# The second attention in tiles of 128 rows, with two probability buffers and 64-row rotary products

**Profile.** The page is one execution under the profiler, slowest core; times in us unless marked ns, Lnnn a source line. Parts: engine busy times, 40 slices in busy tenths (PEclk is TensorE's granted clock), DMA queues, the critical chain, the costliest instruction groups (busy, mean ns, idle before and its releaser), DMA issues.

```text
span 1107.4 us, 15356 instructions
## 1 busy us (share of the span) xinstructions
PE 817.5 (74%) x5378; PEld 565.9 (51%) x5378; DVE 662.8 (60%) x1758; ACT 380.0 (34%) x923; POOL 309.2 (28%) x375
## 2 busy tenths in 40 slices
PE   7998899977988839776788798898875443256570
PEld 5675455556776728664455454554442122245560
DVE  2563776644666664344659789798867886722221
ACT  2342334330111202210566666677744331111110
POOL 1401000002221106326232333142221222047763
PEclk9799999997998859996889899999985565568885
DMA  9300000000000065973100000000009200224446
GB/s 338 107 1 1 0 1 1 1 1 1 1 1 1 29 204 184 293 233 125 47 1 10 1 2 11 2 1 1 2 2 422 86 1 0 76 65 78 81 78 142
DMA packets 30856, 72.87 MB, mean 66 GB/s; under 512 B 6806, under 2 KB 17751, under 8 KB 29404
## 3 DMA queue, kind: packets, MB, share of 16 engines
q1 hardware_dynamic: 22332, 56.67, 14.4%
q0 software_dynamic: 8448, 15.21, 7.0%
HBM read 57.69 MB, written 14.17 MB: 65 GB/s over the span
## 4 chain that ended last, share of the span: by engine, by line
PE 47%; DVE 23%; issue 15%; POOL 6%; ACT 6%; DMA 4%; SPq 0%; DVEq 0%; POOLq 0%; ACTq 0%
PE psum L1370 5%; DVE attn_region L2046 4%; PE psum L1820 3%; PE psum L709 3%; PE psum L1088 3%; PE psum L1863 2%; PE psum L1060 2%; PE psum L1846 2%; PE psum L1069 2%; POOL scratch L1768 2%; PE psum L1379 2%; PE psum L1072 2%; PE psum L740 2%; PE psum L362 2%; ACT attn_region L1974 1%
## 5 line engine op out<-in xcount | busy, mean ns | idle before, releaser
L1974 ACT ACTIVATE attn_region<-attn_region 128x256 f32<-128x256 f32 x256 | 126.8, 497 | 35.3 <-DVE attn_region L2051 35.1
L1863 PE MATMUL psum<-ident,attn_region 128*128 128x128 f32 x640 | 107.7, 293 | 19.4 <-DVE scratch L2064 12.1
L2046 DVE CUSTOM_DVE_ANT_0 attn_region<-psum,attn_region 128x256 f32<-128x256 f32 x256 | 93.0, 419 | 36.6 <-PE psum L1846 30.9
L1863 PEld LDWEIGHTS psum<-ident,attn_region 128*128 128x128 f32 x640 | 69.8, 145 | 73.5 <-issue 60.6
L1420 DVE SCALAR_TENSOR_TENSOR scratch<-scratch,psum 128x256 f32<-128x256 f32 x36 | 15.2, 422 | 128.1 <-ACT scratch L1407 128.1
L201 POOL TENSOR_TENSOR ln_rstd<-ln_mv,minus_half 128x2 f32<-128x2 f32 x20 | 14.3, 715 | 249.6 <-DVE ln_mv L185 249.5
L709 PE MATMUL psum<-ffn_region,xT 128*128 128x512 f32 x128 | 61.8, 621 | 0.0
L2064 DVE COPY scratch<-psum 128x512 f32<-128x512 f32 x80 | 55.0, 688 | 8.1 <-PE psum L1863 7.6
L2773 POOL DMA_INDIRECT l_sums<-ffn_region,scratch x32 | 50.6, 1581 | 25.7 <-DVE ffn_region L2898 17.5
L1768 POOL TENSOR_TENSOR scratch<-attn_region 128x512 f32<-128x512 f32 x16 | 20.4, 1272 | 132.9 <-ACT attn_region L1977 131.7
L1884 PE MATMUL psum<-scratch,attn_region 128*32 128x128 f32 x1024 | 55.5, 289 | 0.9 <-ACT scratch L1990 0.9
(11 more groups left out here) (381 smaller groups left out, 1892.3 us busy)
## 6 DMA issues: line engine op xcount, KB each, us to landing
ffn_region<-in_f_experts_dram SPq DMA_DIRECT2D x33, 384.0 KB, 4.7
attn_region<-in_f_experts_dram SPq DMA_DIRECT2D x4, 3072.0 KB, 20.9
l_expert_rows<-prob SPq DMA_DIRECT2D x16, 256.0 KB, 4.5
ffn_region<-in_f_w_dram SPq DMA_DIRECT2D x1, 2048.0 KB, 11.3
attn_region<-in_l_wo_dram SPq DMA_DIRECT2D x1, 2048.0 KB, 19.6
attn_region<-in_l_w_dram SPq DMA_DIRECT2D x1, 1536.0 KB, 6.3
ffn_region<-in_f_gate_dram SPq DMA_DIRECT2D x1, 1408.0 KB, 6.2
attn_region<-in_l_w_dram SPq DMA_DIRECT2D x4, 256.0 KB, 4.6
```

The source lines that it names most:

```text
L1863: ins = pe.transpose(l2_pt_ps[n % 2][:, t * P:(t + 1) * P], l2_prob[:, u % 2, t, g * P:(g + 1) * P], ident[:, :])
L1974: ins = act.activation(ps, ps, ACT.Exp, bias=l2_neg[:, u % 2, r, g:g + 1], accum_out=l2_sum[:, j, h:h + 1])
L2046: st.mark(dve.tensor_tensor_reduce(out=l2_prob[:, u % 2, g, r * S:(r + 1) * S], in0=l2_sc[g][:, r * S:(r + 1) * S], in1=l2_mask[:, b % 2, ...
```

**Old kernel.**

- median of 3 runs: 1109.04 us (1108.37 to 1109.69)
- the profiled execution's own time: 1109.23 us
- its span in the profile: 1107.4 us
- PE busy: 817.5 us, 74%
- DVE busy: 662.8 us, 60%
- ACT busy: 380.0 us, 34%
- POOL busy: 309.2 us, 28%

**Computes.**

```python
x = x + jnp.tanh(g_ffn[0]) * _L0_ffn_ref(_layernorm(x, axis=-1), ...)
x = x + jnp.tanh(g_xattn[1]) * _L1_xattn_ref(_layernorm(x, axis=-1), ...)
x = x + jnp.tanh(g_ffn[1]) * _L1_ffn_ref(_layernorm(x, axis=-1), ...)
# _L1_xattn_ref: 16 heads of 128, rotary part of 64, 64 keys a batch
q_c = q @ W_dq
q_nope = (q_c @ W_uq).reshape(b, lq, H, HD).transpose(0, 2, 1, 3)
q_rope = _rope((q_c @ W_qr).reshape(b, lq, H, R).transpose(0, 2, 1, 3), lq)
scores = (einsum('bhqd,bkhd->bhqk', q_nope, k_nope) + einsum('bhqr,bkr->bhqk', q_rope, k_rope)) * scale
scores = jnp.where(good[:, None, :, :], scores, NEG)
attn = jax.nn.softmax(scores, axis=-1)
out = jnp.einsum('bhqk,bkhd->bqhd', attn, v).reshape(b, lq, H * HD)
return out @ W_o
```

**Modification.** The stage's programs are written by tile n (0 to 7) in place of batch and half. The probabilities alternate between `prob` and a part of the feed-forward's region, so a mask waits for the transposes of two tiles before. Scores of tile n + 1 are asked for ahead of the transposes of tile n, and rotary groups of tile n + 2 stand between. The first batch's layer norm, turn, compression and first rotary group, and the second batch's layer norm, are put into the last two tiles of the feed-forward ahead. The rotary scores are products of 64 rows, one head each (half the partitions, 64 columns): even heads go to one bank, odd heads to the other, in turns, and the mask puts the heads back in order. Some buffers of this stage and of the next feed-forward move to other places in the scratch region. The cut diff leaves removed lines out where the kernel above has them.

```diff
...
                 turn_kept(t, 0)
                 if t + 1 < NT:
                     up(t + 1, 1)
+                else:
+                    l1_compress(pe, 0)
                 turn_kept(t, 1)
...
                 keys_of(t)
                 if t + 2 < NT:
                     gate(t + 2)
+                elif t + 1 < NT:
+                    turn_first_queries()
+                else:
+                    l1_rotary(pe, 0, 0)
                 values_of(t)
...
                     if t % TB == 0 and t + TB < NT:
                         normalise(t // TB + 1)
+                    if t == NT - 2:
+                        l1_normalise(dve, st, 0)
                     if t % TB and t:
                         add(t - 1)
...
                 else:
                     add(t - 1)
+                    l1_normalise(dve, st, 1)
...
+            rotated(0)
+            rotated(1)
+            for n in range(NT):
+                i = n // TB
+                if n + 2 < NT:
+                    rotated(n + 2)
+                if n % TB:
+                    ln_gpsimd(pool, LN_F[i])
+                elif i + 2 < B:
+                    ln_gpsimd(pool, LN_A[i + 2])
...
+        def l1_rotary(pe, n, k):
+
+            j = n % TB
+            if k == 0:
+                pe.wait_ge(s_qc_out, n // TB + 1)
+            pe.wait_ge(s_qrot, 4 * n + k + 1)
+            if n == 0 and k == 1:
+                pe.wait_ge(s_vals_out, H1 // 2)
+            for a in range(2):
+                for e in range(2):
+                    h = 2 * (2 * k + e)
+                    ins = pe.matmul(qr_ps[k % 2][:, (2 * a + e) * P:(2 * a + e + 1) * P], l1_qr[:, a, h * R1:(h + 2) * R1],
+                                    qcT[:, j * P:(j + 1) * P], start=True, stop=True)
+            ins.then_inc(s_qr, 1)
...
+            def scores(n):
+                i, j = n // TB, n % TB
+                if n == 0:
+                    pe.wait_ge(s_krdiag, 3 + B)
+                pe.wait_ge(s_qrT, 4 * n + 6)
+                pe.wait_ge(s_masked, n + 1)
+                pairs = l1_keys[:, i, :, :].rearrange("p (g a) k -> p a g k", a=2)
                 for a in range(2):
...
+                    pe.matmul(sc1_ps[:, a * BANK:(a + 1) * BANK], qcT[:, j * P:(j + 1) * P], pairs[:, a, :, :], start=True, stop=False)
+                for g in range(H1 // 2):
+                    for a in range(2):
+                        rows = slice(R1 * a, R1 * a + R1)
+                        ins = pe.matmul(sc1_ps[:, a * BANK + g * SK:a * BANK + (g + 1) * SK], qrT[rows, g, j * P:(j + 1) * P],
+                                        krdiag[rows, i, a, :], start=False, stop=(g == H1 // 2 - 1))
                 ins.then_inc(s_score, 1)
...
+            rotary(0, (1, 2, 3))
+            turn(1)
+            rotary(1, (0, 1))
+            scores(0)
+            rotary(1, (2, 3))
+            for n in range(NT):
+                i = n // TB
+                if n + 1 < NT:
+                    scores(n + 1)
+                if n % TB == 0:
+                    if i + 1 < B:
+                        l1_compress(pe, i + 1)
+                    turn_probs(n)
+                    rotary(n + 2, range(4))
+                    if i:
+                        pe.wait_ge(s_qc_out, min(i + 2, B))
+                        turn_rows(i - 1)
+                else:
+                    rotary(n + 2, (0, 1))
+                    if i + 2 < B:
+                        turn(i + 2)
+                    turn_probs(n)
+                    rotary(n + 2, (2, 3))
+                    if i:
+                        pe.wait_ge(s_res, n + 2 * NT + 1)
+                        logits(i - 1)
+                weigh(n)
...
+            exponential(0)
+            for n in range(NT):
+                i = n // TB
+                if n % TB == 0 and i + 1 < B:
+                    l1_compressed(act, i + 1)
+                if n % TB and i + 2 < B:
+                    turn_evac(act, turns, xT)
+                turned_out(n)
+                if n + 1 < NT:
+                    exponential(n + 1)
+                if n % TB == 0 and i:
+                    rows_turned(i - 1)
...
+            def mask(n):
+                dve.wait_ge(s_score, n + NT + 2)
+                dve.wait_ge(s_ptT, n + NT)
+                dve.tensor_tensor(l1_prob[n % 2].rearrange("p (g a k) -> p a g k", a=2, k=SK),
+                                  sc1_ps.rearrange("p (a g k) -> p a g k", a=2, k=SK),
+                                  unseen[:, n:n + 1, :].unsqueeze(1).to_broadcast([P, 2, H1 // 2, SK]), ALU.add).then_inc(s_masked, 1)
+
...
             for k in range(4):
...
+                multiply(0, k)
+            for k in range(2):
+                multiply(1, k)
+            mask(0)
+            maxima(0)
+            subtract(0)
+            for k in range(2, 4):
+                multiply(1, k)
+            divide(0)
+            for n in range(NT):
+                i = n // TB
+                if n + 1 < NT:
+                    mask(n + 1)
+                    if n % TB:
+                        multiply(n + 2, 0)
+                    maxima(n + 1)
+                    if n % TB:
+                        multiply(n + 2, 1)
+                    subtract(n + 1)
+                    for k in range(2 if n % TB else 0, 4):
+                        multiply(n + 2, k)
+                    divide(n + 1)
+                add(n)
+                if n % TB:
+                    dve.wait_ge(s_res, 2 * NT + n + 2)
+                    ln_moments(dve, st, i)
+                    rows_scaled(i)
+                elif i + 2 < B:
+                    l1_normalise(dve, st, i + 2)
...
```

More of the change, by code:

```diff
@@ L202, in ln_gpsimd, with turn_batch @@
                                ALU.pow).then_inc(s_ln_rstd, 1)
-        def turn_batch(pe, turns, src):
+        def turn_batch(pe, turns, src, turn=turn):
             pe.wait_ge(s_turn_out, turns.now())
@@ L212, in turn_batch, with turn_evac @@
             turns.k += 1
-        def turn_evac(act, turns, dst):
+        def turn_evac(act, turns, dst, ps=bank(0)):
             act.wait_ge(s_turned, turns.now() + 1)
-            act.activation(flat(dst[:, :, :]), bank(0), ACT.Copy).then_inc(s_turn_out, 1)
+            act.activation(flat(dst[:, :, :]), ps, ACT.Copy).then_inc(s_turn_out, 1)
             turns.k += 1
@@ L627, in flamingo @@
         l1_wo = attn_region.take([P, H1, D])
+        qcT = attn_region.take([QC1, S])
         kv_h = scratch.take([P, 4, 2, CT])
@@ L704, in l0_ffn_gpsimd @@
                 ln_gpsimd(pool, b + B)
+            for b in range(2):
+                ln_gpsimd(pool, LN_A[b])
         def l0_ffn_tensor(pe, turns):
@@ L747, in turn, with turn_first_queries @@
                 turn_batch(pe, turns, xn)
+            def turn_first_queries():
+                pe.wait_ge(s_ln_norm, LN_A[0] + 1)
+                pe.wait_ge(s_hid, NT + 1)
+                turn_batch(pe, turns, xn, bank(4).rearrange("p (c s) -> p c s", c=C))
+                assert turns.now() == TURNS_A[0]
             def compress_context():
@@ L865, in l0_ffn_scalar @@
                     heads_out(t)
+                if t == NT - 1:
+                    l1_compressed(act, 0)
                 if t % TB == 0 and t + TB < NT:
@@ L870, in l0_ffn_scalar @@
                 keys_out(t)
+                if t == NT - 2:
+                    turn_evac(act, turns, xT, bank(4))
                 values_out(t)
@@ L952, in flamingo @@
         scratch.restart()
+        qrT = scratch.take([P, H1 // 2, S])
+        qrot = scratch.take([P, 2, 2, 2 * P])
         xn_all1 = scratch.take([P, NT, D])
         xT_all1 = scratch.take([P, C, T])
-        qcT = scratch.take([QC1, S])
-        qrot = scratch.take([P, 2, 2, 2 * P])
-        qrT = scratch.take([P, H1 // 2, S])
+        l1_prob = [prob[:, :], ffn_region.tensor[:, 0:H1 * SK]]
         scratch.at = scratch.tensor.shape[1] - F1_WORDS
@@ L991, in l1_attn_gpsimd, with rotated @@
                 pool.sem_inc(signal, start)
-            def rotated(i, j):
-                pool.wait_ge(s_score, i * TB + (NT + j))
+            def rotated(n):
+                j = n % TB
+                pool.wait_ge(s_score, n + NT)
                 for k in range(4):
-                    pool.wait_ge(s_qrot, i * 8 + (4 * j + k + 3))
+                    pool.wait_ge(s_qrot, 4 * n + k + 3)
                     pool.tensor_tensor(qrT[:, 2 * k:2 * k + 2, j * P:(j + 1) * P],
@@ L1016, in flamingo, with l1_compress, l1_compressed, l1_normalise @@
         qr_ps = [bank(5), bank(6)]
-        qc_ps = bank(0)[0:QC1, 0:S]
+        qc_ps = [bank(3 if b == 0 else 0)[0:QC1, 0:S] for b in range(B)]
+        def l1_compress(pe, b):
+            pe.wait_ge(s_turn_out, TURNS_A[b])
+            for c in range(C):
+                ins = pe.matmul(qc_ps[b], l1_dq[:, c, :], xT[:, c, :], start=(c == 0), stop=(c == C - 1))
+            ins.then_inc(s_qc, 1)
+        def l1_compressed(act, b):
+            act.wait_ge(s_qc, b + 1)
```

(146 more changed lines are left out.)

**Outcome.** Run time went down by 2.8%.

The changed kernel took 1076.12 us, the median of four runs (1073.53 to 1081.17), beside 1108.70 us for the kernel before (1103.59 to 1109.69): a ratio of 0.9721 with a 95% interval of 0.9674 to 0.9767.

The account below looks back on a forecast made before the run. The prediction took TensorE as nearly the bound of the second attention's steady part; 9.5 us from six tiles, 9.5 us at the entry and 2 us at the end made 21 us, forecasting 1088 us, range 1078 to 1099 us.

Parts of the forecast that it names:

- the floor of a tile: Second attention's steady tiles: each falls from 16.1 us to about TensorE's records, 14.5 us; six tiles save some 9.5 us.
- a softmax that owns the only buffer: Second attention's steady part: TensorE, waiting in order for the softmax holding the only probability buffer, idles 5 us per batch.
- The end of the stage: From the second attention's last scores to its last logits: the chain stays serial, counted as a 2 us gain.
- The entry: Start of the second attention: work moved into the feed-forward's end brings second tile's scores some 11 us earlier, 9.5 us counted.
- The 1.5 us allowed for a longer feed-forward: End of the feed-forward: the moved layer norm delays its last tile by about 1.5 us, taken off the 11 us.
- the lower of the two prices: 64-row rotary products: cost stays near 1.8 us per tile if row halves load side by side; otherwise about 1.4 us more.
- The strongest way to end slower: Products load serially (8 x 1.4 us), feed-forward delayed 3 us, VectorE becomes the bound: 1123 us; chance of slower 0.05.

**Why the prediction was right in direction and too small.**

**The main cause.** With the new order of the programs and the second probability buffer together, TensorE hardly waits between tiles, and its clock stays up: from the second tile's scores to the eighth's its idle time fell from 11.5 to 1.5 us and its records by 6.3 us, so that six tiles take 80.2 us in place of 96.5. Other profiles agree: 79.0 us with the products of 128 rows put back and 81.4 us with the work that had been moved into the feed-forward put back, and 94.8 us in the old order with the second buffer. Neither half does it: the second buffer in the old order gave a ratio of 0.998 to the kernel before (no difference), the new order with one buffer 1.0085 (a little slower), both together 0.9721. The order puts scores and rotary groups of later tiles in front of each point where TensorE waited; the buffer lets VectorE start the next mask, and after it the rotary multiplications that free TensorE's banks, without waiting for the transposes of the tile before. With one buffer, TensorE waits 5.4 us a batch for these banks.

**The step that failed: the floor of a tile.** The prediction took TensorE's records of a tile before, 14.5 us, as what a tile could fall to, and got 9.5 us for six tiles; they gave 16.3 us. Those records were no floor. The 29.03 us that it read for two tiles held matmuls at a lowered clock (0.93 over the six tiles; 0.95 in the stretch it used), and the stretch was somewhat longer than two tiles, with 177 records in place of 169; over the six tiles the records of one were 14.2 us (84.94 / 6). After the change a tile takes 13.4 us, with 13.1 us of records (78.65 / 6) at a granted clock of 0.99. The clock is what moved them: with the products of 128 rows put back, the six tiles have nearly as many records as before (502 and 507), and these took 75.7 us at a clock of 1.00 in place of 84.9 at 0.93. Signs of it were in the trace of before: after a wait of 2.60 us the turn of a batch took 1.08 us and the transposes behind it 1.91 us, where they took 0.63 and 1.04 us in the batch ahead. Idle time was priced once, as the wait, and not a second time, as slower work after it.

**That the clock follows the waits was tried, not only read.** In the new order with one buffer the six tiles took 109.9 us at a mean clock of 0.86; with the same waits filled by useless products they took 96.2 us at 0.99, and the kernel's ratio to the one before fell from 1.0085 to 0.9914. The Trainium skill describes such a clock in "TensorE: Matmul & The Clock Gate", Part 1: the clock has two levels, and "the default state is throttled, and activity releases the throttle"; this case's traces agree, 0.50 (1.2 GHz) over 3.5 us right after a wait of 2.57 us and 1.00 (2.4 GHz) over two filled tiles. Slow products do not follow every wait, though: before the change, a turn and its transposes ran at 1.00 right behind a wait of 2.95 us. And in the kernel before, filling the waits shortened the six tiles in its profile to 92.4 us without a measurable change of the time (ratio 0.9995, 0.996 to 1.0031), so what the clock is worth to the whole kernel is shown for the new order only.

**What was waited for, as the prediction put it, was wrong.** It said that the program waits for a softmax that owns the only buffer. In the old order TensorE's waits over six tiles were 5.5 us for the next batch's normalised rows and 4.8 us for rotated queries, and both stayed when the second buffer was given to it alone. The softmax comes in only through VectorE's order: it normalises these rows right behind its division of a tile's probabilities. The buffer matters only once the order has taken these waits away.

**The end of the stage: 6.5 us in place of 2, but only in this pair of profiles.** From the eighth scores to the last logits 26.9 us became 20.4. The clock is 4.0 us of it. In the two profiles:

```profile
381.80:385.30 3.50, 3.43 (x17) 3.43 (x17) 0.01 (x1) 1.42 (x3) 0.00 (x0) 0.50 0.00 0
385.30:391.80 6.50, 6.46 (x17) 4.86 (x16) 0.00 (x1) 0.00 (x0) 0.00 (x0) 0.56 0.00 0
```

```profile
356.40:358.60 2.20, 1.89 (x16) 1.80 (x16) 0.37 (x1) 1.04 (x2) 0.00 (x0) 1.00 0.00 0
358.60:362.40 3.80, 3.72 (x16) 2.96 (x16) 0.00 (x0) 0.38 (x2) 0.00 (x0) 1.00 0.00 0
```

The first fence is before, the second after: the last transposes took 1.97 and 1.11 us, the last weighing 6.41 and 3.73 us, the last turn 1.13 and 0.67 us. This part is not firm. In four other profiles with the new order (products of 128 rows put back, the moved work put back, one buffer, one buffer with the waits filled) the same stretch took 23.7 to 24.2 us at a mean clock of 0.76 to 0.83, and in the two others with the old order 24.9 and 26.8 us. The 2 us of the prediction are nearer to these; some 4 us of the 6.5 are one profile's luck with the clock.

**The entry: the size came out, the reason only in part.** The prediction had 9.5 us for moving the first batch's norm, turn, compression and rotary group into the feed-forward. The profiles give 10.3 us from the feed-forward's last addition to the second tile's scores, and 9.4 us counted from the feed-forward's first product (174.2 us before, 164.8 after; two other profiles of the old order have 172.6 and 172.7). Putting the moved work back cost 9.4 us by the ratios too (0.9806 against 0.9721, with intervals that overlap at their ends), but in the profile of that kernel the second tile's scores come 169.5 us after the feed-forward's first product: read so, the moved work is 4.7 us of the gain, and the other 3 to 5 us came with the rest of the change. That the sum came out near 9.5 is thus in part luck. The 1.5 us allowed for a longer feed-forward were not needed: from its first product to its last addition it took 137.3 us before (140 in the two other profiles) and 138.2 after.

**The 64-row products cost nothing measurable, as the lower of the two prices said.** The prediction had the cost stay near 1.8 us a tile if the two row halves load their weights side by side, and rise by 1.4 us if not. Their 32 passes took 1.93 us a tile, the 16 wide ones 1.78 us, and with the wide ones put back the kernel had the same ratio (0.9718). The Trainium skill's "TensorEngine Tiling (Array Packing)", Tiling Modes, says that different tiles can load weights and multiply in parallel; the trace fits this: 1.93 / 32 = 60 ns a pass, under the 100 ns of a whole-array pass with 16 columns. No run had all passes in one half, so that the two halves are the reason is not shown by itself.

The strongest way to end slower, with VectorE as the new bound, did not come: its work in six tiles is 64.9 us of 80.2.

**What to carry to other kernels.**

Where an engine waits in order, give it work queued ahead and the buffer that lets the others run ahead, and try the two together: each alone may measure nothing, or worse. Price a TensorE wait twice, once for the idle time and once for products behind it that may run at the lower clock, and take a stage's floor from pieces at a granted clock of 1.00, not from its busy sum. Cut such a stretch at the same event of the program at both ends. Before a small difference in a stage is believed from one profile, look at how far other runs of the same kernel lie apart.

**What the runs showed of the hardware that was not expected.**

- Useless products in TensorE's waits made a kernel faster (its ratio to the kernel before went from 1.0085 to 0.9914): the weighing of a tile went from 5.68 us back to 3.70 us.
- Waits of 0.69, 1.98 and 2.71 us in each batch, with runs of several us of matmuls between them, lowered the mean granted clock over six tiles to 0.86; filled, it was 0.99.
- The clock did not fall at every wait: behind one of 2.95 us a turn took 0.63 us at a granted clock of 1.00, and behind one of 2.60 us, a batch later, 1.08 us at 0.50.
- Products of 64 rows, 128 weight columns and 64 moving columns, in turns on the two row halves and into two banks, went at 60 ns a pass; 128-row passes with 16 moving columns took 100 ns.
